# Shared expert of the last five groups moved behind the convolutions, last groups routed in smaller parts, output turned ahead of layer 1

## The chip, the cores and the metric

The kernel runs on one core of one Trainium2 chip. The core has five engines with a queue each: TensorE (PE, matmuls), VectorE (DVE), ScalarE (ACT), GpSimd (POOL) and SyncE (SP, which here only starts DMAs). They run beside each other and wait for one another by semaphores. The metric is the device time of one execution in microseconds. Of the kernel before, three runs took 1299.7, 1303.41 and 1303.58 us; the median is 1303.41.

## What is computed

x has the shape (128, 32, 512): 128 samples, 32 channels, 512 positions. Four convolutions along the positions, whose weights are scaled for each sample by its style and normalised, give h of the same shape. Its 128 x 32 rows of 512 are then 4096 tokens of width 512 for a mixture of 16 experts with a shared one; the result is added to x.

```
for i, typ in enumerate(('same', 'upsample', 'same', 'downsample')):
    s = style @ mod_w[i].T + mod_b[i]
    weight = SCALE * w[i] * s[:, None, :, None]
    weight = weight * rsqrt(sum(weight * weight, axis=(2, 3)) + EPS)
    h = conv(typ, h, weight) + b[i]        # blur behind 'upsample', ahead of 'downsample'

scores = sigmoid(h @ gate_w.T) + bias
topk_w, topk_idx = top_k(scores, 4)
topk_w = topk_w / (sum(topk_w) + 1e-20)
out = sum over the 4 chosen e: topk_w * (silu(h @ Wg[e].T) * (h @ Wu[e].T)) @ Wd[e].T
out = out + (silu(h @ Sg.T) * (h @ Su.T)) @ Sd.T     # shared expert
return x + out
```

`h` starts as x. gate_w has 16 rows; Wg, Wu, Wd have an inner width of 256, and so has the shared expert (Sg, Su, Sd).

## The kernel before, in words

The 4096 tokens are 32 groups of 128. Precision comes from hi and lo parts: every product is hi x hi and hi x lo (`hi_passes`, L214) and lo x hi (`lo_passes`, L221), so an operand is first copied as its hi part (ScalarE or VectorE) and then subtracted to give its lo part (VectorE).

*First part, the bodies.* `body(g)` runs on every engine, for g = 0 to 34 at most, those of g = 5 to 28 in a hardware loop of six turns with four bodies each (`u` is the place in the turn). TensorE's order in a body is: layer 0 of group g+1 (bank 0), layer 1 of group g (banks 1, 2), the turn (transpose) of the output rows of group g-2 (L1125, into bank 5), layer 3 of group g-1 (bank 3), the running counts of routing (L1144 to 1148, bank 7; they come in some bodies only), the shared expert's up matmuls (12 of 512 columns, bank 6), layer 2 of group g, the turn of z (L1078, bank 7), the router's logits (L1193, L1194, bank 4) and the shared expert's down matmuls (six, bank 5). The turned rows are copied as `xt_hi` by ScalarE (L560) and subtracted as `xt_lo` by VectorE (L890). Gate and product of the shared expert give `z` (ScalarE L573, VectorE L895, L896); its turned form is `zt_hi` (ScalarE L582) and `zt_lo` (VectorE L907); the output row `orow` is added to x on VectorE (L937) and written by SP.

*Routing.* VectorE sums the logits (L857), chooses four experts (L795 to 802), marks them in a mask (L807 to 820), adds the mask to the running counts (`settle`, L827 to 831), and works out each token's place in its expert's list (`places`, last instruction L844). This is done for four groups at a time in the loop, in three bodies: chosen at the end of one body, marked at the end of the next, settled and placed in the one behind. The last four groups (28 to 31) are routed one at a time. GpSimd then writes the list entries with indirect DMAs (`scatter`, L399, four for each group). In the loop it scatters the first of four groups at once and the rest behind a semaphore of a later body.

*Between the parts.* When the last scatter has landed, SP reads the lists back (L361), VectorE casts the token numbers (L994), GpSimd gathers the first rows (L428), and VectorE makes a table of jobs (L963 to 990). The first routed expert's weights are split into hi and lo here, too (ScalarE L500, VectorE L779).

*Second part, the jobs.* For every expert its list is worked off in jobs of 256 tokens: gathered rows are turned (L1225), up, gate, z, down (L1247 to 1265), scaled by the token's weight (L1030), and added to the output by an indirect DMA (L441). There are 69 of these.

What sets the order is code order on each engine and the semaphores; no scheduler moves instructions.

## Time and profile before

| | before |
|---|---|
| median of three runs | 1303.41 us |
| the profiled execution | 1299.99 us, its span 1298.3 us |
| TensorE busy | 1149.5 us, 89% |
| VectorE busy | 799.9 us, 62% |
| GpSimd busy | 536.4 us, 41% |
| ScalarE busy | 517.0 us, 40% |
| mean granted TensorE clock | 0.949 |

The span begins with the first instruction that the profiler records and ends with the last; the time is the device's for the whole execution. A steady body takes 14.67 us (turn of the output at 105.90, the next at 120.57). The bodies take the first 565 us or so, the jobs run from 628 to 1287 us. In a timeline row the number behind the start is the busy time, "x4" the number of like instructions merged into the row, and the bracket the idle time of the engine in front of it with what ended that.

### The profile page before, as it was taken

The page shows a single profiled execution, that of the slowest core. Times are in us where ns is not written, and L with a number is a line of the kernel's source. Part 1 is how long each engine was busy: PE and PEld are TensorE (multiplying, and loading weights), DVE is VectorE, ACT ScalarE, POOL GpSimd, SP SyncE. Part 2 cuts the span into 40 slices and gives each one's busy share as a digit, 9 for nine tenths or more (in the row PEclk, how much of TensorE's full clock was granted, in tenths as well). Part 3 has the DMA queues.
Part 4 walks back from the last instruction along what each step waited for, and adds up shares of the span by engine and source line. Part 5 has one row for each costly group of instructions (what it writes and reads, how often), then busy time and mean ns, then how long its engine had stood idle before and what let it go on. Part 6 is the DMA issues. An engine that isn't in the chain of part 4 may idle for free. (4 is left out here: it accounts for less than half of the span.)

```text
span 1298.3 us, 24748 instructions
## 1 busy us (share of the span) xinstructions
PE 1149.5 (89%) x7149; PEld 1011.4 (78%) x7150; DVE 799.9 (62%) x2043; ACT 517.0 (40%) x1245; POOL 536.4 (41%) x635
## 2 busy tenths in 40 slices
PE   4999797987969797862799999999999999999995
PEld 3778575776858575741699999999999899999995
DVE  8777575675747475754556565565656755555653
ACT  5766464554636454521223232332323432222321
POOL 1000313131130403154565665666565656665653
PEclk9999898998979898986799999999999999999998
DMA  6766354553635453410577667676766777666664
GB/s 226 196 151 151 90 134 109 130 125 101 151 77 137 106 132 94 110 46 25 146 147 153 121 112 157 113 158 114 148 121 151 160 155 154 121 107 114 109 111 76
DMA packets 140377, 163.58 MB, mean 126 GB/s; under 512 B 31456, under 2 KB 97088, under 8 KB 138816
## 3 DMA queue, kind: packets, MB, share of 16 engines
q0 software_dynamic: 35696, 74.34, 32.0%
q1 hardware_dynamic: 104320, 88.63, 25.4%
q10 hardware_dynamic: 336, 0.32, 0.1%
q8 instruction: 10, 0.16, 0.1%
q14 instruction: 15, 0.12, 0.0%
HBM read 74.58 MB, written 55.18 MB: 100 GB/s over the span
## 5 line engine op out<-in xcount | busy, mean ns | idle before, releaser
L399 POOL DMA_INDIRECT lists<-entry,place x128 | 126.2, 986 | 465.2 <-DVE place L844 348.1
L1247 PE MATMUL bank<-xt_hi,wup_hi 128*128 128x256 f32 x1104 | 278.2, 284 | 1.7 <-issue 1.7
L1247 PE MATMUL bank<-xt_hi,wup_lo 128*128 128x256 f32 x1104 | 277.9, 284 | 0.0
L441 POOL DMA_INDIRECT out_rows<-yb,sid x140 | 225.8, 1613 | 91.8 <-DVE yb L1030 67.7
L1247 PEld LDWEIGHTS bank<-xt_hi,wup_hi 128*128 128x128 f32 x1104 | 212.4, 192 | 6.1 <-issue 3.6
L1247 PEld LDWEIGHTS bank<-xt_hi,wup_lo 128*128 128x128 f32 x1104 | 212.7, 193 | 2.5
L526 ACT ACTIVATE t<-bank,cB,cA 128x256 f32<-128x256 f32 (+1 forms) x384 | 172.0, 534 | 102.0 <-PE bank L221 84.4
L428 POOL DMA_INDIRECT xg<-h_rows,gid x140 | 141.7, 1012 | 121.4 <-PE bank L1225 78.0
L1251 PE MATMUL bank<-xt_lo,wup_hi 128*128 128x256 f32 x1104 | 177.8, 283 | 0.0
L1251 PEld LDWEIGHTS bank<-xt_lo,wup_hi 128*128 128x128 f32 x1104 | 152.8, 192 | 0.0
L1030 DVE TENSOR_SCALAR yb<-bank,all_lists 128x512 f32<-128x512 f32 x138 | 99.9, 748 | 84.9 <-DMA out_rows<-yb,sid 50.8
L637 ACT ACTIVATE zt_hi<-z 128x256 fp32r<-128x256 f32 x138 | 57.6, 417 | 230.8 <-DVE z L1020 225.4
L633 ACT ACTIVATE sg<-bank 128x256 f32<-128x256 f32 x138 | 52.4, 380 | 213.9 <-PE bank L1251 198.1
L1263 PE MATMUL bank<-wdn_hi,zt_hi 128*128 128x512 f32 x276 | 115.0, 417 | 2.2 <-ACT zt_hi L637 2.1
L214 PE MATMUL bank<-x_hi,cwt_hi 128*128 128x512 f32 (+1 forms) x256 | 104.3, 411 | 8.5 <-ACT x_hi L520 6.9
L1265 PE MATMUL bank<-wdn_hi,zt_lo 128*128 128x512 f32 x276 | 108.7, 394 | 0.0
L1263 PE MATMUL bank<-wdn_lo,zt_hi 128*128 128x512 f32 x276 | 107.8, 391 | 0.0
L214 PE MATMUL bank<-x_hi,cwt_lo 128*128 128x512 f32 (+1 forms) x256 | 100.9, 394 | 0.0
L221 PE MATMUL bank<-x_lo,cwt_hi 128*128 128x512 f32 (+2 forms) x384 | 94.7, 354 | 3.3 <-DVE x_lo L709 3.3
L1001 DVE TENSOR_TENSOR xt_lo<-bank,xt_hi 128x512 fp32r<-128x512 f32 x140 | 90.3, 686 | 11.3 <-ACT xt_hi L620 7.0
L704 DVE TENSOR_TENSOR zt_lo<-z,zt_hi 128x256 fp32r<-128x256 f32 x138 | 58.6, 424 | 61.9 <-ACT zt_hi L637 55.2
L1020 DVE TENSOR_TENSOR z<-z,bank 128x256 f32<-128x256 f32 x138 | 58.2, 422 | 61.9 <-PE bank L1251 57.4
(203 smaller groups left out, 2105.5 us busy)
## 6 DMA issues: line engine op xcount, KB each, us to landing
x<-x1p SPq DMA_DIRECT2D x64, 384.0 KB
wraw<-in_Wup SPq DMA_DIRECT2D x11, 1024.0 KB
xraw<-in_xq SPq DMA_DIRECT2D x32, 260.0 KB, 2.7
xbase<-in_x SPq DMA_DIRECT2D x32, 256.0 KB
h_rows<-hrow SPq DMA_DIRECT2D x128, 64.0 KB
out_rows<-orow SPq DMA_DIRECT2D x32, 256.0 KB
x<-x1p SPq DMA_DIRECT2D x64, 127.0 KB
wdraw<-in_Wdn SPq DMA_DIRECT2D x11, 512.0 KB
```

The lines of the kernel that those rows point to most:

```text
L214: r = pe.matmul(dst, lhs[a if data_moves else 0], rhs[0 if data_moves else a], start=n == 0 and a == 0, stop=False)
L221: r = pe.matmul(dst, lhs[0 if data_moves else 1], rhs[1 if data_moves else 0], start=False, stop=last and n == len(terms) - 1)
L399: pool.indirect_dma_start(out=lists, out_offset=bass.IndirectOffsetOnAxis(ap=place[:, home, r, k:k + 1], axis=0), in_=entry[:, home, r, k, ...
L428: pool.indirect_dma_start(out=xg[:, u, :], out_offset=None, in_=h_rows, in_offset=bass.IndirectOffsetOnAxis(ap=gid[:, u:u + 1], axis=0)).t ...
L441: pool.indirect_dma_start(out=out, out_offset=bass.IndirectOffsetOnAxis(ap=sid[:, u:u + 1], axis=0), in_=yb[:, u, :], in_offset=None, comp ...
L526: r = act.activation(dst[:, n], src[:, n], ACT.Identity, scale=cA[:, l, bass.ds(g * NB + b, 1)], bias=cB[:, l, bass.ds(g * NB + b, 1)])
L1001: dve.tensor_tensor(xt[1][:, u].rearrange("p c t -> p (c t)"), bank[4 + u][:], xt[0][:, u].rearrange("p c t -> p (c t)").bitcast(F32), ALU ...
L1030: dve.tensor_scalar(yb[:, u, :], bank[6 + u][:], all_lists[:, bass.ds(at + u, 1), 1], None, ALU.mult).then_inc(S["b_y"], 1)
L1247: pe.matmul(dst, lhs[a], rhs[0], start=k == 0 and a == 0, stop=False)
L1251: r = pe.matmul(dst, lhs[0], rhs[1], start=False, stop=k == HC - 1)
L1263: pe.matmul(bank[6 + u][:], zt[0][:, u, c, :], wdn[b][a][:, c, :], start=c == 0 and a == 0, stop=False)
L1265: r = pe.matmul(bank[6 + u][:], zt[1][:, u, c, :], wdn[b][0][:, c, :], start=False, stop=c == IC - 1)
```

## The change

1. **Late shared experts.** `LATE = 5`: the bodies of g = 29 to 33 no longer hold the shared expert of groups 27 to 31. They still turn the output of these groups, into buffers that have come free (`turned_out`), and make their logits. Behind all bodies there are loops of `late_up`, `late_turn` and `late_down` on TensorE, `late_gate` and `late_z_in` on ScalarE, and `late_z`, `late_z_in` and `late_out` on VectorE, two groups in flight in two sets of banks.
2. **Routing of the last groups in smaller parts.** The hardware loop is one turn shorter (g = 5 to 24), bodies 25 to 33 are written out, and `ENDS` says how many groups are chosen, marked and settled in which body: groups 20 to 23 together as before, 24 and 25, 26 and 27, and the last four one by one. Group 31 is settled among the late work (`last_places`). Before, 24 to 27 were routed together.
3. **Lists.** GpSimd scatters each part when its places are ready, then loads the lists itself (before: SP); the cast of all token numbers goes, since GpSimd casts the two columns that a gather needs. The job table is made in two pieces inside the late loop on VectorE. The memset of `yb` moves from VectorE, between the lists and the first job, to GpSimd's start.
4. **The turn.** In every body the turn of group g-2's output stands between layer 0 and layer 1 on TensorE, into bank 4 (before: behind layer 1, into bank 5); `xt_hi` and `xt_lo` stand between the two halves of layer 1 on ScalarE and VectorE (before: behind both). The logits go to bank 0 (before: bank 4), so that layer 0 of the next body waits for VectorE's sum of them; this sum stands right behind `zt_lo` on VectorE.
5. **First routed expert's weights.** SP loads them in body 1 (before: 2), and ScalarE and VectorE split them in bodies 3 and 4 (before: behind the bodies).

The core of the diff. First the numbers that say when the last groups are routed (count, body in which they are chosen, marked, settled, buffer, seat), and the loop of bodies:

```
+    LATE = 5
+
+    FULL = ROUNDS - 1
+    F = FULL * R
+    ENDS = [(R, F + 1, F + 2, F + 3, 2, 0), (2, F + 4, F + 4, F + 5, 3, 0), (2, F + 5, F + 5, F + 6, 3, 2)]
+    ENDS += [(1, F + 6 + n, F + 6 + n, F + 7 + n, n % 2, 0) for n in range(R)]
...
-            with eng.Fori(0, ROUNDS - 1) as it:
+            with eng.Fori(0, FULL - 1) as it:
                 for u in range(R):
                     body(it * R + (R + 1 + u), it, u)
-            for g in range(LAST + 1, end):
+            for g in range(F + 1, end):
                 body(g, None, None)
```

TensorE's body:

```
                 if within(g, 0, G - 1):
+                    if within(g, 3, G + 1):
+                        pe.wait_ge(S["logit_ready"], g - 2)
                     layer0(g + 1)
+                if stage:
+
+                    pe.wait_ge(S["h_ready"], g - 1)
+                    if not (early and g == 2):
+                        pe.wait_ge(S["xt_lo"], g - 2)
+                    for c in range(HC):
+                        r = pe.transpose(bank[4][:, P * c:P * c + P], hrow[:, odd, c, :], ident[:])
+                    r.then_inc(S["xt_t"], 1)
                 if conv:
...
-                if stage:
-
-                    pe.wait_ge(S["h_ready"], g - 1)
-                    if not (early and g == 2):
-                        pe.wait_ge(S["o_ready"], g - 2)
-                    for c in range(HC):
-                        r = pe.transpose(bank[5][:, P * c:P * c + P], hrow[:, odd, c, :], ident[:])
-                    r.then_inc(S["xt_t"], 1)
```

VectorE's body (ScalarE's has `xt_hi` in the same place; both split the first routed expert's weights at the end of bodies 3 and 4):

```
+                for ph in range(2):
+                    if ph == 1 and stage:
+                        dve.wait_ge(S["xt_hi"], g - 1)
+                        hi, lo = [a.rearrange("p q (b c) -> p q b c", b=NB) for a in turned_out(g)]
+                        dve.tensor_tensor(lo, bank[4][:].rearrange("p (b q c) -> p q b c", b=NB, q=Q),
+                                          hi.bitcast(F32), ALU.subtract).then_inc(S["xt_lo"], 1)
+                    if conv:
                         dve.wait_ge(S["t2_ready"], g * 2 + (ph + 1))
...
                     if conv:
+                        if ph == 1 and shared:
+                            gathered()
...
-                if conv:
-                    gathered()
...
+                if early and g in (R - 1, R):
+                    for c in range(HC + IC):
+                        if c // 3 == g - (R - 1):
+                            weights_lo(1, 1, c)
```

TensorE behind the bodies:

```
+            def late_up(n):
+                if n < G - LATE + 2:
+                    pe.wait_ge(S["t3_ready"], 2 * G)
+                pe.wait_ge(S["z_ready"], n - 1)
+                terms = up(turned_out(n + 2), 0)
+                hi_passes(pe, bank[LATE_UP[n % 2]][:], terms)
+                lo_passes(pe, bank[LATE_UP[n % 2]][:], terms).then_inc(S["up_done"], 1)
...
+            late_up(G - LATE)
+            prefix(NUMBERS, 1)
+            for n in range(G - LATE + 1, G):
+                late_up(n)
+                late_turn(n - 1)
+                if n == G - LATE + 1:
+                    pe.wait_ge(S["pos_ready"], NUMBERS)
+                    pe.matmul(bank[7][:, 0:E], ones[:], mask[:, R], start=True, stop=True).then_inc(S["count_done"], 1)
+                late_down(n - 1)
+            late_turn(G - 1)
+            late_down(G - 1)
```

VectorE behind the bodies:

```
+            late_z(G - LATE)
+            last_places()
+            for n in range(G - LATE + 1, G):
+                late_z(n)
+                late_z_in(n - 1)
+                if n == G - LATE + 1:
+                    jobs_of_experts()
+                if n == G - LATE + 2:
+                    table_of_jobs()
+                late_out(n - 1)
+            late_z_in(G - 1)
+            late_out(G - 1)
```

GpSimd behind the loop:

```
-            pool.wait_ge(S["place_ready"], ROUNDS)
-            scatter(3, 0, "scattered")
-            for r in range(R):
-                if r:
-                    scatter(3, r, "scattered")
-                pool.wait_ge(S["place_ready"], ROUNDS + r + 1)
-                scatter(r % 2, 0, f"scattered{r % 2}")
...
+            full_round(FULL, FULL - 1)
+            for n, (many, _, _, _, home, seat) in enumerate(ENDS[1:]):
+                pool.wait_ge(S["place_ready"], FULL + 1 + n)
+                for r in range(many):
+                    scatter(home, seat + r, "scattered" if many > 1 else f"scattered{home}")
...
+            pool.dma_start(all_lists[:], lists.rearrange("(p n) w -> p n w", p=P)).then_inc(S["lists_loaded"], 16)
```

Three places show what stands in a row on an engine, before and after. The first is TensorE in a steady body of the loop, from the low passes of layer 0 to the end of layer 1; `cwt` are the convolutions' weights, `x_lo` is layer 0's input and `x` layer 1's. Before:

```order
L221 MATMUL bank<-x_lo,cwt_hi 128x512 [waits x0_lo]
L221 MATMUL bank<-x_lo,cwt_hi 128x512
L1111 REGISTER_ALU
L1116 REGISTER_ALU [waits t3_ready]
L214 MATMUL bank<-x,cwt_hi 128x512 [waits x1_stacked]
L214 MATMUL bank<-x,cwt_lo 128x512
L221 MATMUL bank<-x,cwt_hi 128x512
L214 MATMUL bank<-x,cwt_hi 128x512 [waits x1_stacked]
L214 MATMUL bank<-x,cwt_lo 128x512
L221 MATMUL bank<-x,cwt_hi 128x512
L1125 MATMUL bank<-ident,hrow 128x128 [waits o_ready,h_ready]
L1125 MATMUL bank<-ident,hrow 128x128 x3
```

After (here from the same low passes on):

```order
L229 MATMUL bank<-x_lo,cwt_hi 128x512 [waits x0_lo]
L229 MATMUL bank<-x_lo,cwt_hi 128x512
L1232 MATMUL bank<-ident,hrow 128x128 [waits xt_lo,h_ready]
L1232 MATMUL bank<-ident,hrow 128x128 x3
L1242 REGISTER_ALU
L1247 REGISTER_ALU [waits t3_ready]
L222 MATMUL bank<-x,cwt_hi 128x512 [waits x1_stacked]
L222 MATMUL bank<-x,cwt_lo 128x512
L229 MATMUL bank<-x,cwt_hi 128x512
L222 MATMUL bank<-x,cwt_hi 128x512 [waits x1_stacked]
L222 MATMUL bank<-x,cwt_lo 128x512
L229 MATMUL bank<-x,cwt_hi 128x512
```

The four transposes of `hrow` stand in front of the six matmuls of layer 1 and wait for `xt_lo` of the group before; they waited for its output row (`o_ready`) when they stood behind.

The second is TensorE's end of the first part. Before, the last shared expert's down matmuls, the last counts, and the first turn of gathered rows (`xg`):

```order
L214 MATMUL bank<-wdn_hi,zt_hi 128x512 [waits zt_hi]
L214 MATMUL bank<-wdn_lo,zt_hi 128x512
L214 MATMUL bank<-wdn_hi,zt_hi 128x512
L214 MATMUL bank<-wdn_lo,zt_hi 128x512
L221 MATMUL bank<-wdn_hi,zt_lo 128x512 [waits zt_lo]
L221 MATMUL bank<-wdn_hi,zt_lo 128x512
L1144 MATMUL bank<-mask,tri 128x16 [waits zt_lo,mask_ready]
L1148 MATMUL bank<-mask,ones 128x16
L1215 MATMUL bank<-mask,ones 128x16 [waits pos_ready]
L1225 MATMUL bank<-ident,xg 128x128 [waits o_ready,b_gathered0,w_lo]
L1225 MATMUL bank<-ident,xg 128x128 x3
```

After, one step of the late loop: the low passes of up for group 28, the turn of z and the down matmuls of group 27, and the first up matmul of group 29, whose input was put into `x1p`:

```order
L229 MATMUL bank<-wup_hi,x_lo 128x512 x4
L1171 MATMUL bank<-ident,z 128x128 [waits z_ready,zt_lo,logit_ready]
L1171 MATMUL bank<-ident,z 128x128
L1353 MATMUL bank<-mask,ones 128x16 [waits pos_ready]
L222 MATMUL bank<-wdn_hi,zt_hi 128x512 [waits zt_hi,o_ready,h_ready]
L222 MATMUL bank<-wdn_lo,zt_hi 128x512
L222 MATMUL bank<-wdn_hi,zt_hi 128x512
L222 MATMUL bank<-wdn_lo,zt_hi 128x512
L229 MATMUL bank<-wdn_hi,zt_lo 128x512 [waits zt_lo]
L229 MATMUL bank<-wdn_hi,zt_lo 128x512
L222 MATMUL bank<-wup_hi,x1p 128x512 [waits z_ready]
```

The count of all masks (L1353) has moved into the first step of the late loop, and behind a group's down matmuls stands the next group's up instead of the gathered rows.

The third is VectorE at the same end. Before, the last group's output row, counts, places, and the start of the job table (`cnt`):

```order
L907 TENSOR_TENSOR zt_lo<-bank,zt_hi 128x256 [waits zt_hi]
L937 TENSOR_TENSOR orow<-xbase,bank 128x512 [waits o_written1,base_loaded1,down_done]
L830 TENSOR_TENSOR mask<-mask 128x16 [waits prefix_done]
L831 TENSOR_TENSOR pos<-bank,region 128x16
L837 TENSOR_TENSOR hotpos<-hot,pos 128x64 [waits pos_ready]
L838 TENSOR_REDUCE key<-hotpos 128x4 [waits dve_step]
L839 CAST key_i<-key 128x4 [waits dve_step]
L841 TENSOR_SCALAR lane_i<-key_i 128x4 [waits dve_step]
L842 TENSOR_SCALAR col_i<-key_i 128x4
L844 ISA place<-lane_i,col_i 128x8 [waits dve_step]
L963 COPY cnt<-bank 128x15 [waits count_done]
L965 TENSOR_SCALAR cnt<-bank 128x1
```

After, from the instruction behind the places of the last group on:

```order
L1023 TENSOR_TENSOR z<-sg,bank 128x256 [waits sg_ready]
L1024 TENSOR_TENSOR z<-z,bank 128x256 [waits dve_step]
L1028 TENSOR_TENSOR zt_lo<-bank,zt_hi 128x256 [waits zt_hi]
L1047 COPY cnt<-bank 128x15 [waits count_done]
L1049 TENSOR_SCALAR cnt<-bank 128x1
L1050 TENSOR_TENSOR over<-cnt,thresh 128x256 [waits dve_step]
L1051 TENSOR_TENSOR spread<-before,over 128x272 [waits dve_step]
L1052 TENSOR_REDUCE njobs<-over 128x16
L1053 TENSOR_REDUCE rank<-spread 128x17 [waits dve_step]
L1054 TENSOR_TENSOR spread<-before,njobs 128x272
L1055 TENSOR_REDUCE job<-spread 128x17 [waits dve_step]
L1035 TENSOR_TENSOR orow<-xbase,bank 128x512 [waits o_written1,base_loaded1,down_done]
```

The places of group 31 and the first piece of the job table (L1047 to 1055) now stand ahead of the output row of group 27 (L1035), with `z` of group 28 (L1023, L1024) and `zt_lo` of group 27 (L1028) between them; before, places and table came behind the output row of group 31.

## Rows read from the trace of the kernel before

**Rows 1.** Busy time by stretch; the first line names the columns.

```profile
core 0: us, PE busy (x) PEld busy (x) DVE busy (x) ACT busy (x) POOL busy (x), PEclk, DMA share, GB/s
30.00:137.00 107.00, 104.33 (x537) 85.32 (x538) 81.15 (x244) 71.17 (x178) 0.13 (x1) 1.00 0.64 160
137.00:516.00 379.00, 315.15 (x1575) 254.08 (x1574) 237.76 (x742) 191.62 (x482) 91.02 (x92) 0.91 0.47 115
...
567.00:600.00 33.00, 17.11 (x71) 12.29 (x69) 12.06 (x65) 7.18 (x17) 18.23 (x19) 0.71 0.08 22
600.00:628.00 28.00, 2.39 (x9) 1.52 (x9) 14.02 (x42) 1.19 (x2) 13.02 (x16) 0.50 0.30 104
628.00:1287.00 659.00, 653.45 (x4692) 613.80 (x4692) 394.25 (x750) 205.84 (x474) 400.82 (x483) 1.00 0.68 131
```

**Rows 2.** Timeline: shared expert in two steady bodies (start, busy, engine, line, operation).

```profile
108.91 0.47 PE L214 MATMUL bank<-wup_hi,xt_hi 128*128 128x512 f32 x1 [0.28 <-ACT xt_hi L560]
...
110.60 0.39 PE L214 MATMUL bank<-wup_lo,xt_hi 128*128 128x512 f32 x1
...
111.00 0.76 PEld L221 LDWEIGHTS bank<-wup_hi,xt_lo 128*128 128x128 f32 x4 [0.44 <-DVE xt_lo L890]
...
130.95 0.42 DVE L907 TENSOR_TENSOR zt_lo<-bank,zt_hi 128x256 fp32r<-128x256 f32 x1
...
131.91 0.62 PE L221 MATMUL bank<-wdn_hi,zt_lo 128*128 128x512 f32 x2
```

**Rows 3.** Timeline: the stall of one turn of the loop.

```profile
494.91 1.16 POOL L399 DMA_INDIRECT lists<-entry,place  x1 [38.29 <-DVE place L844]
...
502.67 0.38 PE L1078 MATMUL bank<-ident,z 128*128 128x128 f32 x2
...
512.30 0.38 ACT L582 ACTIVATE zt_hi<-bank 128x256 fp32r<-128x256 f32 x1 [7.43 <-remote]
...
512.73 0.80 PE L214 MATMUL bank<-wdn_hi,zt_hi 128*128 128x512 f32 x1 [8.88 <-ACT zt_hi L582]
```

**Rows 4.** Groups by line: busy us, mean ns, idle before and its releaser.

```profile
L399 POOL DMA_INDIRECT lists<-entry,place x128 | 126.2, 986 | 465.2 <-DVE place L844 348.1 <-DVE x_lo L704 82.6 <-issue 34.4
...
L937 DVE TENSOR_TENSOR orow<-xbase,bank 128x512 f32<-128x512 f32 x32 | 21.8, 681 | 8.4 <-remote 4.9 <-PE bank L221 3.4
...
L896 DVE TENSOR_TENSOR z<-z,bank 128x256 f32<-128x256 f32 x32 | 13.5, 421 | 1.1
```

**Rows 5.** Timeline: VectorE's bodies 29 and 32, scatters of the tail.

```profile
519.09 0.43 DVE L721 CAST x1p<-t 128x512 fp32r<-128x512 f32 x1 [2.52 <-ACT t L526]
...
551.93 0.97 POOL L399 DMA_INDIRECT lists<-entry,place  x1 [23.58 <-DVE place L844]
...
568.01 0.68 DVE L890 TENSOR_TENSOR xt_lo<-bank,xt_hi 128x512 fp32r<-128x512 f32 x1
...
610.63 0.96 POOL L399 DMA_INDIRECT lists<-entry,place  x1 [0.30 <-issue]
```

**Rows 6.** Timeline: the tail beside the scatters.

```profile
573.88 0.16 DVE L844 CUSTOM_DVE_ANT_0 place<-lane_i,col_i 128x8 uint16<-128x8 uint16 x1 [0.18 <-issue]
...
574.78 0.38 ACT L582 ACTIVATE zt_hi<-bank 128x256 fp32r<-128x256 f32 x1 [1.69 <-remote]
...
575.88 0.16 DVE L820 TENSOR_SCALAR tok<-tok 128x4 f32<-128x4 f32 x1
...
587.62 0.60 ACT L560 ACTIVATE xt_hi<-bank 128x512 fp32r<-128x512 f32 x1 [12.46 <-remote]
...
605.25 1.25 POOL L399 DMA_INDIRECT lists<-entry,place  x1 [0.30 <-issue]
```

**Rows 7.** Timeline: from the lists to the first job.

```profile
620.95 1.08 PE L1225 MATMUL bank<-ident,xg 128*128 128x128 f32 x4 [20.76 <-issue]
...
625.28 1.11 PE L1225 MATMUL bank<-ident,xg 128*128 128x128 f32 x4 [3.25 <-DMA xg<-h_rows,gid]
...
628.06 0.58 PE L1247 MATMUL bank<-xt_hi,wup_hi 128*128 128x256 f32 x1 [1.67 <-issue]
```

More of the change, by code:

```diff
@@ L1140, in body @@
                 if many:
-                    pe.wait_ge(S["mask_ready"], number)
-                    pe.wait_ge(S["zt_lo"], g - 2)
-                    pe.matmul(bank[7][:, 0:many * E], tri[:], mask[:, 0:many], start=True, stop=False)
-                    for r in range(many):
-                        if r:
-                            pe.matmul(bank[7][:, r * E:many * E], ones[:], mask[:, 0:many - r], start=False, stop=False)
-                        ins = pe.matmul(bank[7][:, r * E:r * E + E], ones[:], mask[:, R], start=False, stop=r == many - 1)
-                    ins.then_inc(S["prefix_done"], 1)
-                if stage:
+                    pe.wait_ge(S["zt_lo"], min(g - 2, G - LATE) if early else g - 2)
+                    prefix(number, many)
+                if is_late(g):
+                    pe.wait_ge(S["xt_hi"], g - 1)
+                    pe.wait_ge(S["xt_lo"], g - 1)
+                    logits(g)
+                if shared:
                     if early and g == 2:
```

318 lines of the change are left out of this document (196 added, 122 removed).

## The prediction

> **What bounds the kernel now.** I read the stage table first (busy time of every engine by stretch), then the timeline of one steady body of the loop, then the timeline around the long gaps, then that of the stretch between the last convolution and the first routed job. The table shows four stages [rows 1]. From 137 to 516 us (the loop of bodies) TensorE works 315.15 of 379 us; from 628 to 1287 us (routed jobs) 653.45 of 659, so that stage is full, and nothing of it is changed. Between them it works 17.11 of 33 us (567 to 600) and 2.39 of 28 (600 to 628), at a granted clock of 0.71 and 0.50: there lies time that the change can take.
>
> In a steady body TensorE is nearly full and waits at two places for the shared expert's input [rows 2]: the first up matmul (108.91) has 0.28 us idle before it, ended by ScalarE's xt_hi; the weight load of the low passes (111.00) has 0.44 us, ended by VectorE's xt_lo.
>
> The loop's other loss is a stall [rows 3]. Twelve list scatters on GpSimd start at 494.91; at one each 1.27 us they end near 510. The turn of z is done at 503.05, yet ScalarE's copy, which waits for it alone, starts at 512.30, 7.43 us of it booked as "remote", and TensorE's down matmul follows at 512.73 after 8.88 us idle. The work was done; the signal of it came late. Six bodies show this gap, all with such a burst.
>
> In the tail the scatters are the chain. The first scatter of groups 24 to 31 starts at 551.93, the last at 610.63 and ends at 611.6 [rows 5]. Only then can the lists be read: first turn of gathered rows 620.95, second 625.28, first job matmul 628.06 [rows 7].
>
> **The change part by part.** All sums are in the times of the profiled execution (1299.99 us; the three runs lie at 1299.7, 1303.41 and 1303.58, their median 3.4 above it).
>
> *The turn in front of layer 1.* It issues the same four transposes; TensorE gains nothing by the move itself. The copies xt_hi and xt_lo now lie between the halves of layer 1 and are done before up is reached. What goes: 0.28 us idle before the first up matmul; before the low passes, a matmul at its neighbours' spacing (two in 0.62 us, 0.39 long: 0.23 apart) would stand at 110.83 and stands at 111.00, so 0.15 [rows 2]. That is 0.43 us a body. Bodies g = 2 to 28 are 27; in the six with a stall the restart is set by the burst's end, so 21 count: 21 x 0.43 = 9 us. Bounds: 0 (the wait turns up elsewhere) and 27 x 0.48 = 13. What is late next: layer 1's second half is evacuated behind the two copies, some 0.7 us later, and layer 2 needs it only behind the up matmuls (12 x 0.23 = 2.8 us). The logits move into the bank of layer 0, so the next layer 0, and with it all of TensorE, waits for VectorE's sum of the logits, now issued right behind zt_lo. zt_lo ends at 131.37, the sum is a small instruction of some 0.2 us, and the down matmuls last to 132.53 with the next matmul due at 132.37: some 0.5 us to spare [rows 2]. I take -9.
>
> *Weights of the first routed expert.* Six copies on ScalarE and six subtractions on VectorE (512 columns each, as the output row's 0.68 us [rows 4]) leave the tail for bodies 3 and 4. TensorE works 104.33 of 107 us there, VectorE 81.15 [rows 1]; VectorE's 4.1 us go into its 25.85 free ones. Cost 0; without that cover 4.
>
> *Bodies 29 to 31 without the shared expert.* VectorE loses z (two of 0.42), zt_lo (0.42) and the output row (0.68), 1.94 us a body [rows 2, 4]; TensorE loses 18 matmuls, 4.2 us. VectorE begins these bodies at 519.09 and ends them at 568.01, 48.9 us in all [rows 5]. Bound by VectorE they lose 5.8, bound by TensorE 12.6. Bursts of eight scatters now run in bodies 30 and 31 (from 530 and 547), where before only four stood, and twelve cost 8.9 us [rows 3]: up to 4 us each may come back. I take -5.3, nearest to VectorE's rows; bounds -12.6 and +2.
>
> *Routing in smaller parts.* Groups 24 and 25 get their places at the end of body 29 (530), 26 and 27 at that of body 30 (547), 28 at that of body 31, before body 32 begins at 568.0 - 5.3 = 562.7 (561), then 29 at 567, 30 at 573 and 31 at 579: bodies 32 and 33 hold only a turn, its copies, the logits and a routing of some 3 us, since the last place of one group (573.88) and the end of the next one's mark (576.04) are 2.2 apart [rows 6] and logits and sigmoid come in front. Of the four last scatters, at 1.27 us (0.99 busy [rows 4] and 0.3 issue), the last ends at 579 + 1 + 5 = 585, not at 611.6. GpSimd loads the lists itself, in its queue behind the last scatter; the cast of all ids goes. At the distance of before (611.6 to 620.95, 9.35 us) gathered rows can be turned at 594. On SP the late output rows now stand behind all bodies; only the first scatter-add waits for these.
>
> *The late shared experts.* They begin on TensorE when body 33's logits are done, about 571 (two bodies of some 4 us from 562.7). Up of group 27 takes 2.8; then the mask of group 31 is waited for (the 3 us above), so up of 28 begins at 576. From there each group is up 2.8, turn 0.4, ScalarE's copy 0.4, down 1.4 and handoffs, 5.4 us: 5 x 5.4 = 27, end 603. From the second turn to the first job matmul are 2.8 us [rows 7]: first job at 606, not 628.06. The job table runs on VectorE beside it. Bounds: 597 (5 x 4.2 us with no handoff shown, behind the lists' 594) and 624 (below).
>
> *Sum:* -9 in the loop, 606 - 628.06 = -22 behind it (with the 5.3), jobs and end unchanged: 1299.99 - 31 = 1269 for an execution like the profiled one. Two of the runs of before lie 3.5 above it, so I forecast 1271.
>
> **The rivals.**
>
> *The loop gains nothing* (0.2). A steady body may be held by VectorE's chain as well. VectorE's 237.76 of 379 us [rows 1] speak against it. Only the 22 us stay: 1278, reported 1280.
>
> *The late chain starves* (0.14). Late TensorE work is one handoff after another, and scatters run beside it until 585. In the burst of sixteen that began at 566.9, ScalarE waited 1.69 us ("remote") before 574.78, and 12.46 before 587.62 [rows 6]; that stretch had a clock of 0.71 [rows 1]. If each group takes 9 us (4.2 at half clock is 8.4, and a handoff), the first job stands at 576 + 45 + 3 = 624: 4 us here and 9 in the loop, 1287, reported 1289. Against it: bursts of four have pauses. The Trainium skill ("TensorE: Matmul & The Clock Gate", Part 1, "What's actually happening") has an idle TensorE run at 1.2 GHz; the trace agrees, with 0.50 in the emptiest stretch [rows 1], and that speaks for this case.
>
> *VectorE holds up the scatters* (0.04). The late groups' VectorE work stands beside the last scatters. One of them took 1.25 us beside the table work [rows 6], 0.26 over the mean; on all 16 late ones 4.2 us, inside the 9 us (594 to 603) by which the lists are ahead. At twice the spacing, 16 x 1.27 = 20 us, it shows as +11: 1280, reported 1282. The Trainium skill ("SBUF — State Buffer", "SBUF: two separate sides", and the section behind it on bandwidth) says that VectorE in a two-port mode keeps GpSimd from writing descriptors, 620 ns becoming 3100; by that the 16 would take 40 us more, and nothing be gained. The mean of 0.99 us over all 128 [rows 4] does not bear it out.
>
> *Slower: layer 0 waits for the logits' sum* (0.08). If VectorE comes to the sum late, TensorE waits in every body, at bank 0. Break-even is 31 / 28 = 1.1 us a body beyond the 0.5; at 1.8 us, as when a hi copy and its subtraction and one more stand in front, 28 x 1.8 = 50: 1319, reported 1321.
>
> *The stalls shrink* (0.06). With the copies moved, the handoff that a burst holds back may be another, with less behind it. Half of 5 x 8.9 gone gives 1249.
>
> **How the numbers follow.** Forecast 0.48, its own range 1260 to 1280; rivals 0.2, 0.14, 0.04, 0.08, 0.06. A measurement here tells 0.3% (3.9 us) from no change: 1299.5 to 1307.3. Faster: all but the slower case and the worst of the starved one, 0.86; within 0.3%, 0.06; slower, 0.08. The range leaves out the slower case and the end of the shrunken stalls: 1254 to 1291.
>
> **What would show it.** Right: no idle before the up matmuls; a steady body 0.43 us shorter; the stalls still there, five in the loop and one behind it; last scatter ending near 576 (585 less the loop's 9), first job matmul near 597, late up to late up 5.4 us; jobs 659 us. Wrong: idle in front of layer 0 that VectorE's sum ends (slower); late up matmuls 0.4 us apart or ScalarE waiting several us "remote" there (starved); scatters over 1.6 us apart in the tail (held up).

## The result

The changed kernel takes 1280.23 us (median of 8 runs, 1276.0 to 1283.06) against 1301.96 us for the kernel before (8 runs, 1299.41 to 1304.39): a ratio of 0.983, interval 0.981 to 0.985. That is 21.7 us less. The prediction named 1271 us and a range of 1254 to 1291, so the time lies in the range and the sign is right, but only two thirds of the 31 us came. The profiled execution of after took 1281.86 us (span 1280.1), 18.1 us less than that of before, and these 18.1 are what the traces can be asked about.

Stage table of after (columns as in [rows 1]; the last bodies run to 574, the late shared experts to 605, then the jobs):

```profile
30.00:137.00 107.00, 105.65 (x554) 89.08 (x555) 87.81 (x256) 76.91 (x190) 3.13 (x3) 1.00 0.67 165
137.00:510.00 373.00, 307.00 (x1565) 257.69 (x1564) 234.59 (x734) 188.62 (x476) 87.88 (x89) 0.89 0.47 116
553.00:574.40 21.40, 12.73 (x51) 9.75 (x50) 12.15 (x72) 4.14 (x11) 9.66 (x10) 0.68 0.06 13
574.40:605.00 30.60, 23.53 (x100) 17.43 (x99) 18.24 (x56) 4.49 (x12) 8.92 (x11) 0.93 0.32 104
605.00:632.00 27.00, 25.20 (x161) 23.33 (x162) 13.16 (x25) 8.63 (x19) 14.07 (x17) 0.89 0.70 174
632.00:1266.00 634.00, 629.65 (x4533) 590.98 (x4531) 380.00 (x723) 197.68 (x455) 386.58 (x467) 1.00 0.68 132
```

From the last bodies (553) to the first job (605) TensorE is still not full: 12.73 of 21.40 us and 23.53 of 30.60, at a granted clock of 0.68 and 0.93. The first jobs, 605 to 632, have 25.20 of 27 us at 0.89; before, the stage of the jobs was full from its start (653.45 of 659 us at 1.00).

Where the 18.1 us are, by landmarks on TensorE: the turn of the output rows in bodies 8, 24, 29 and 32, and the first job matmul. Up to body 31 the turn now stands six matmuls (1.4 us) earlier in its body; the fourth column is cleared of that. Each column is one profile.

| stretch | before | after | change, cleared | forecast |
|---|---|---|---|---|
| start to the turn of body 8 | 135.18 | 130.00 | -3.8 | |
| body 8 to 24, four turns of the loop | 285.97 | 288.38 | +2.4 | |
| body 24 to 29 | 97.47 | 91.49 | -6.0 | -9 for these three |
| body 29 to 32 | 46.39 | 43.10 | -4.7 | -5.3 |
| body 32 to the first job matmul | 63.05 | 52.18 | -10.9 | -16.7 |
| first job matmul to the end | 670.22 | 675.01 | +4.8 | 0 |

**The loop.** Groups of instructions by line (busy us, mean ns, then the idle time in front and what ended it). Before, the first up matmul, the first down matmul and the copy of z that down waits for:

```profile
L214 PE MATMUL bank<-wup_hi,xt_hi 128*128 128x512 f32 x128 | 53.4, 417 | 11.3 <-ACT xt_hi L560 5.4 <-issue 5.2
...
L214 PE MATMUL bank<-wdn_hi,zt_hi 128*128 128x512 f32 x64 | 32.9, 513 | 62.4 <-ACT zt_hi L582 60.1 <-issue 2.3
...
L582 ACT ACTIVATE zt_hi<-bank 128x256 fp32r<-128x256 f32 x32 | 12.3, 383 | 73.6 <-remote 46.2 <-PE bank L1078 27.4
```

After:

```profile
L222 PE MATMUL bank<-wup_hi,xt_hi 128*128 128x512 f32 x116 | 47.1, 406 | 0.0
...
L222 PE MATMUL bank<-wdn_hi,zt_hi 128*128 128x512 f32 x64 | 32.7, 511 | 70.4 <-ACT zt_hi L622 65.4 <-issue 2.6 <-ACT zt_hi L664 1.9
...
L622 ACT ACTIVATE zt_hi<-bank 128x256 fp32r<-128x256 f32 x27 | 10.3, 383 | 68.5 <-remote 53.9 <-PE bank L1171 14.6
...
L433 POOL DMA_INDIRECT lists<-entry,place x128 | 126.2, 986 | 436.2 <-DVE place L899 313.5 <-DVE x_lo L759 74.0 <-issue 48.7
```

The 11.3 us of idle time in front of the up matmuls have gone, all of it. In front of the down matmuls 62.4 have become 70.4, and ScalarE's "remote" in front of zt_hi 53.9 instead of 46.2, in ten places instead of seven. One turn of the loop in the timeline shows which:

```profile
133.07 1.16 POOL L433 DMA_INDIRECT lists<-entry,place  x1 [112.23 <-DVE place L899]
...
139.92 0.38 PE L1171 MATMUL bank<-ident,z 128*128 128x128 f32 x2
...
150.47 0.38 ACT L622 ACTIVATE zt_hi<-bank 128x256 fp32r<-128x256 f32 x1 [7.42 <-remote]
...
150.90 0.79 PE L222 MATMUL bank<-wdn_hi,zt_hi 128*128 128x512 f32 x1 [9.80 <-ACT zt_hi L622]
...
162.40 0.97 POOL L433 DMA_INDIRECT lists<-entry,place  x1 [14.12 <-DVE x_lo L759]
...
165.03 0.38 PE L1171 MATMUL bank<-ident,z 128*128 128x128 f32 x2
...
168.21 0.38 ACT L622 ACTIVATE zt_hi<-bank 128x256 fp32r<-128x256 f32 x1 [3.53 <-remote]
...
168.64 0.80 PE L222 MATMUL bank<-wdn_hi,zt_hi 128*128 128x512 f32 x1 [2.43 <-ACT zt_hi L622]
```

The stall of [rows 3] is there, 9.80 us instead of 8.88: TensorE arrives sooner, the end is set by the burst. A second one is new. The 16 scatters of a round run as twelve and, behind a semaphore of the next body, four; these last four start at 162.40, the turn of z follows at 165.03, and ScalarE's copy waits until 168.21, 1.0 us behind the end of the last scatter (166.21 + 0.97). Before, the same four ran from 165.64 and TensorE turned z at 169.76, as they ended. Behind such gaps TensorE runs slower:

```profile
150.90:155.12 4.22, 4.22 (x12) 3.32 (x13) 3.03 (x10) 0.86 (x2) 0.00 (x0) 0.65 0.00 0
...
170.00:173.93 3.93, 3.93 (x10) 2.88 (x9) 3.19 (x18) 0.00 (x0) 0.00 (x0) 0.50 0.10 39
```

The granted clock is 0.65 behind the first gap and 0.50 (1.2 GHz) behind the second, where matmuls start 0.43 us apart instead of 0.23. Before, the stretch from these down matmuls to the next turn of the output had 1.00 in two of the four turns of the loop and 0.71 in the other two; now it has 0.50 to 0.62 in all four. So a body without scatters lasts 13.84 to 14.2 us (14.6 to 14.7 before), but a turn of the loop, 72.1 us on average, is no shorter than before (71.5).

**Behind the loop.** The last two bodies and the late chain:

```profile
554.13 1.02 ACT L564 ACTIVATE t<-bank,cB,cA 128x256 f32<-128x256 f32 x2 [3.00 <-PE bank L229]
...
556.13 0.47 PE L222 MATMUL bank<-x_hi,cwt_hi 128*128 128x512 f32 x1 [2.46 <-DVE x_hi L986]
...
560.24 0.69 DVE L939 TENSOR_TENSOR x<-bank,x 128x512 fp32r<-128x512 f32 x1
...
561.03 0.48 PE L1213 MATMUL bank<-gwt,x 128*128 128x32 f32 x3 [0.99 <-issue]
...
565.47 0.17 PE L1195 MATMUL bank<-mask,tri 128*128 128x16 bf16 x1 [2.90 <-issue]
...
566.85 0.17 DVE L872 COPY entry<-tok 128x4 f32<-128x4 f32 x1 [1.48 <-DMA lists<-entry,place]
...
567.20 0.68 DVE L939 TENSOR_TENSOR xt_lo<-bank,xt_hi 128x512 fp32r<-128x512 f32 x1
...
567.99 0.79 PE L1213 MATMUL bank<-gwt,xt_hi 128*128 128x32 f32 x3 [2.31 <-issue]
...
569.68 0.77 PE L222 MATMUL bank<-wup_hi,xt_hi 128*128 128x512 f32 x1
...
574.44 0.51 PE L222 MATMUL bank<-wup_hi,x_hi 128*128 128x512 f32 x1
...
602.34 1.06 PE L1366 MATMUL bank<-ident,xg 128*128 128x128 f32 x8 [0.87 <-DVE orow L1035]
...
605.14 0.57 PE L1388 MATMUL bank<-xt_hi,wup_hi 128*128 128x256 f32 x1 [1.74 <-issue]
```

TensorE waits 2.46, 0.99, 2.90 and 2.31 us there, and the up of group 27 starts at 569.68 (the forecast's 571 less the loop's 9 is 562). The two bodies differ. Body 32 (turn at 552.96) still holds layer 3 of group 31. Layer 2's last matmul ends at 553.17, ScalarE starts on its output at 554.13 (1.6 us behind the end of a burst of eight scatters), VectorE's x_hi follows, and TensorE, which has only its turn left meanwhile, waits 2.46 us. It works on layer 3 from 556.13 to 559.92, at a granted clock of 0.56. Only the 0.99 us behind that is a wait for xt_lo (`x` at 560.24). In body 33 (turn at 561.91) VectorE sets the pace: the mask, for which the counts wait 2.90 us, and xt_lo (567.20), for which the logits wait 2.31, come at the end of its routing, and the list entries in front of xt_lo wait another 1.48 us for a scatter that still reads their buffer. The late chain itself runs from 574.44 to 601.47.

**The first jobs.** Three queues as the jobs begin:

```profile
604.40 0.18 POOL L511 COPY sid_next<-pad_i 128x2 int32<-128x2 int32 x1 [12.04 <-DMA out_rows<-orow]
...
604.51 0.36 SPq L386 DMA_DIRECT2D wraw<-in_Wup  x1
...
609.58 0.97 POOL L465 DMA_INDIRECT xg<-h_rows,gid  x1 [0.92 <-POOL gid L501]
...
625.97 0.47 PE L1404 MATMUL bank<-wdn_hi,zt_hi 128*128 128x512 f32 x1 [1.59 <-ACT zt_hi L692]
```

GpSimd has waited 12.04 us for the late output rows before it goes on, and gathers the second job's rows 4.4 us behind the first job matmul (before: at 626.69, 1.4 us ahead of it). SP loads the second expert's weights 0.6 us ahead of the first job (before: 619.19, 9 us ahead). Job 3 begins 34.85 us behind job 0, before 30.50; from then on jobs last 9.4 us in both.

### The profile page after: what moved, and what is told of

Read it like the earlier page. It is cut to its first block and busy times, and to the rows that moved or that the text cites. A ratio compares the mean times of both kernels' runs of the same rounds, so it can differ in the third digit from the quotient of the medians.

```text
span 1280.1 us, 24525 instructions
## 1 busy us (share of the span) xinstructions
PE 1150.2 (90%) x7149; PEld 1024.9 (80%) x7150; DVE 800.9 (63%) x2060; ACT 516.3 (40%) x1246; POOL 537.3 (42%) x637
## 5 line engine op out<-in xcount | busy, mean ns | idle before, releaser
L564 ACT ACTIVATE t<-bank,cB,cA 128x256 f32<-128x256 f32 (+1 forms) x384 | 176.3, 535 | 139.8 <-PE bank L229 96.7
L1404 PE MATMUL bank<-wdn_hi,zt_hi 128*128 128x512 f32 x276 | 115.1, 417 | 3.8 <-ACT zt_hi L692 3.8
L229 PE MATMUL bank<-x_lo,cwt_hi 128*128 128x512 f32 (+2 forms) x384 | 98.6, 365 | 3.3 <-DVE x_lo L764 3.3
L222 PE MATMUL bank<-wdn_hi,zt_hi 128*128 128x512 f32 x64 | 32.7, 511 | 70.4 <-ACT zt_hi L622 65.4
```

The lines of the kernel that those rows point to most:

```text
L222: r = pe.matmul(dst, lhs[a if data_moves else 0], rhs[0 if data_moves else a], start=n == 0 and a == 0, stop=False)
L229: r = pe.matmul(dst, lhs[0 if data_moves else 1], rhs[1 if data_moves else 0], start=False, stop=last and n == len(terms) - 1)
L564: r = act.activation(dst[:, n], src[:, n], ACT.Identity, scale=cA[:, l, bass.ds(g * NB + b, 1)], bias=cB[:, l, bass.ds(g * NB + b, 1)])
L1404: pe.matmul(bank[6 + u][:], zt[0][:, u, c, :], wdn[b][a][:, c, :], start=c == 0 and a == 0, stop=False)
```

## Experiments

The chips differ: the kernel before took 1295.4 us beside the first four, 1301.3 beside the next four, 1292.7 beside three and 1301.1 beside the last, so ratios to it are compared, and stretches of the profiles. One kernel's stalls differ from run to run: the changed loop, body 8 to 24, took 288.4, 288.1, 283.4 and 277.1 us in four profiles. (In the last of these the loop's first burst of twelve cost gaps of 1.2 and 3.1 us instead of 9.7.)

**The turn back behind layer 1.** On TensorE, ScalarE and VectorE:

```
                     layer0(g + 1)
-                if stage:
-
-                    pe.wait_ge(S["h_ready"], g - 1)
...
                 if conv:
...
+                if stage:
+
+                    pe.wait_ge(S["h_ready"], g - 1)
...
                 if within(g, 1, G + 1):
```

> The changed kernel, but the output's turn on TensorE and its two copies stand behind layer 1 again, as before the change; banks, late experts and the rest stay. If the move is worth what the prediction gave it (0.43 us in each of 21 bodies), this comes to 1280 + 9 = 1289 us and the stretch from the turn of body 8 to that of body 24 grows from 288.4 to about 295 us. If, as the trace of after reads, the loop gives the gain back at the third burst of scatters (gap of 2.4 us and half clock behind it), only the bodies ahead of the loop and the last round lose: some 1284 us, and body 8 to body 24 falls to about 286.

1284.74 us, 0.9926 (0.9895 to 0.9957). The stalls read as the second theory has it: five of 8.6 to 8.7 us, and no gap of two us behind the third burst. Body 8 to 24 takes 285.3, not 295, inside the spread of the loop with the move (277.1 to 288.4): in the loop as it stands the move is worth nothing that these profiles can tell. By the ratio the kernel loses more than that theory gave it: 0.9926 against 0.9797 to 0.983 is 9 to 13 thousandths, some 12 to 17 us. In the profiles 3 to 4 of these lie ahead of the loop and some 2 in the round behind it; what the rest is one profile cannot tell, since the changed kernel's own runs beside the next set spread from 1269.7 to 1284.2.

**The last four scatters of a round behind z.**

```
-                    if r == 1 or r == R - 1:
+                    if r == 1 or (r == R - 1 and number is FULL):
                         pool.wait_ge(S["x2_ready"], it * (4 * R) + 4 * (R + 4 + r // 2) + 4)
+                    elif r == R - 1:
+                        pool.wait_ge(S["zt_lo"], it * R + 8)
```

> The changed kernel, but in the loop the last four scatters of a round wait for zt_lo of that body instead of its layer 2 input, so that they start some 6 us later, behind the turn of z. If TensorE's signals are held until about 1 us behind the last scatter, the gap of 2.4 us before down and the half clock behind it go in five turns: 5 x 4.4 = 22 us, 1258 us. If the same four scatters only hold the next signal (the output's turn, so that up waits), half of it: 1270. If VectorE bounds these bodies, nothing: 1280.

1258.41 us, 0.9713 (0.9678 to 0.9748). By the ratios that is 11 to 15 us less than the changed kernel; that the time itself meets the 1258 of the forecast is chance, since this chip ran the kernel before in 1295.4 us. Body 8 to 24 takes 270.1 us instead of 277 to 288; the gaps of 2.4 us are gone, those of some 9.5 stay.

**All 16 scatters spread.**

```
                 for r in range(R):
-                    if r == 1 or r == R - 1:
-                        pool.wait_ge(S["x2_ready"], it * (4 * R) + 4 * (R + 4 + r // 2) + 4)
-                    scatter(2, r, "scattered")
+                    for k in range(TOPK):
+                        if r * TOPK + k == 4:
+                            pool.wait_ge(S["zt_lo"], it * R + 7)
+                        if r * TOPK + k == 10:
+...
+                            pool.wait_ge(S["zt_lo"], it * R + 8)
+                        scatter(2, r, "scattered", (k,))
```

> The changed kernel, but a round's 16 scatters run as 4 (when the places are ready), 6 (behind zt_lo of that body) and 6 (behind zt_lo of the next) instead of 12 and 4. If the stall is the wait for the end of a long burst that lies over the turn of z, both gaps go: 6 x 9.7 + 5 x 4.4 = 80, less some 1.5 us for each burst of six that holds up the output's turn: 1280 - 64 = 1216 us, no gap over 3 us before down in the loop. If each scatter costs TensorE the same wherever it stands (traffic, not a place), 1275 to 1280.

1208.34 us, 0.9335 (0.9303 to 0.9367): 60 to 65 us below the changed kernel by the ratios (0.9797 and 0.983). Body 8 to 24 takes 237.3 us. The same 128 scatters run; their groups and TensorE's by line:

```profile
L222 PE MATMUL bank<-wdn_hi,zt_hi 128*128 128x512 f32 x64 | 27.7, 433 | 3.1 <-ACT zt_hi L670 1.9 <-issue 0.6 <-DVE orow L1041 0.6
...
L433 POOL DMA_INDIRECT lists<-entry,place x128 | 128.1, 1001 | 363.8 <-DVE place L905 258.6 <-DVE zt_lo L972 65.9 <-issue 36.9
```

The idle time in front of the down matmuls is 3.1 us instead of 70.4, at 1001 ns a scatter instead of 986. In each window of six about 1 us of TensorE's time is idle, at another handoff, layer 3's output, whose signal is late now; the two bodies that hold such a window last 15.6 and 15.7 us instead of 13.8 to 14.2:

```profile
148.38 0.97 POOL L433 DMA_INDIRECT lists<-entry,place  x1 [0.30 <-issue]
...
150.97 1.50 ACT L570 ACTIVATE hrow<-bank,cB,cA 128x128 f32<-128x128 f32 x4 [3.25 <-remote]
...
152.62 0.24 PE L222 MATMUL bank<-x_hi,cwt_hi 128*128 128x4 f32 x1 [0.99 <-ACT hrow L570]
```

So it is the handoff over which a burst lies that costs, not the scatters as such. The signals of TensorE that were held longest came 0.9 to 2.2 us behind the burst's last scatter. Bursts were made shorter and put elsewhere at once here; which of the two did how much was not taken apart.

**The two waits ahead of the jobs.** TensorE waits for the late output rows in front of its first job, and SP loads the second expert earlier:

```
             pool.wait_ge(S["table_ready"], 1)
-            pool.wait_ge(S["o_written0"], 16 * (G // 2))
-            pool.wait_ge(S["o_written1"], 16 * (G // 2))
...
+            pe.wait_ge(S["o_written0"], 16 * (G // 2))
+            pe.wait_ge(S["o_written1"], 16 * (G // 2))
...
+                if n == G - LATE + 1:
+                    sp.wait_ge(S["table_ready"], 1)
+                    sp.wait_ge(S["w_lo"], 2 * (HC + IC))
+                    load_expert(sp.value_load(table[0:1, 1:2, 0], min_val=0, max_val=E - 1))
```

> The changed kernel, but TensorE instead of GpSimd waits for the late output rows ahead of the first job, and SP loads the second routed expert's weights as soon as the job table is there, not behind the last output rows. If the 4.3 us that the first three jobs lose against before come from these two queues, 1276 us, and job 4 starts 39.9 us behind job 0 as before, not 44.2. If they come from elsewhere (clock, half-full pipeline), 1280 and 44.

1268.1 us, 0.9799 (0.976 to 0.9838). The changed kernel has 0.983 and, in the next run, 0.9797, so the time shows no gain. The profile does, where it was expected: job 4 starts 40.24 us behind job 0, and from the first job matmul to the end it takes 670.25 us, as before the change (670.22), instead of 675.01 (672.6 in the next run's profile). So the two queues together are what the first jobs had lost. But the first job matmul now comes 54.8 us behind the turn of body 32, not 52.2 (54.1 in the next run's profile).

**The changed kernel on the chip of the next three.**

> The changed kernel itself, as the measure for its neighbours on this chip. 0.983 of the kernel before, some 1275 to 1282 us; the stretch from the turn of body 8 to that of body 24 has taken 283.4 and 288.4 us in two profiles of the same loop code, so it should lie there again.

1278.5 us, 0.9797 (0.9743 to 0.9851); body 8 to 24: 288.1.

**Spread and waits together.**

> The spread scatters (4, 6, 6) and the two moved waits ahead of the jobs together. If their gains add (0.9335 of before for the one, the first three jobs' 4 us for the other), 4 us under the spread kernel: 0.930 of before, some 1204 to 1211 us. If the gather of the second job hangs on something else as soon as the lists come earlier, no better than the spread kernel.

1212.55 us, 0.930 (0.9277 to 0.9324). That is the number of the first theory, but the interval overlaps that of the spread kernel (0.9303 to 0.9367), so it does not show that the gains add. In the profiles the jobs take 671.5 us instead of 676.0, and from the turn of body 32 to the first job matmul 55.5 instead of 51.0: the loaded weights cost elsewhere what they gained:

```profile
526.44 0.35 SPq L386 DMA_DIRECT2D wraw<-in_Wup  x1
...
528.08 0.67 SPq L394 DMA_DIRECT2D xbase<-in_x  x1
...
535.84 0.69 DVE L1042 TENSOR_TENSOR orow<-xbase,bank 128x512 f32<-128x512 f32 x1 [3.40 <-DMA xbase<-in_x]
...
536.67 1.94 PE L1373 MATMUL bank<-ident,xg 128*128 128x128 f32 x8 [2.92 <-DVE orow L1042]
```

The last block of x (528.08) now stands behind the weights on SP's queue, and the last output row waits 3.40 us for it.

**Spread, the turn back.** The edits of the third and the first experiment.

> The spread scatters, with the turn and its copies behind layer 1 again. If the turn's move saves TensorE 0.43 us in every body without a stall (the prediction's term) and only the scatter stalls had eaten it, all 27 bodies show it now: 12 us more than the spread kernel, 0.943 of before, and body 8 to body 24 grows from 237.3 to 244. If VectorE or ScalarE bounds the bodies without a stall, the same 237 and 0.934.

1228.86 us, 0.9431 (0.9412 to 0.9451), and 244.5 us from body 8 to 24, as the first theory has it. With the stalls out of the way the move is worth 7.2 us in 16 bodies, 0.45 each on average, and 0.0096 of the whole, 12.5 us. But the mean hides two sizes. The four bodies of a turn from body 8 on last 14.69, 15.61, 15.77 and 15.04 us here, and 13.87, 15.55, 15.71 and 14.20 with the turn in front: the move is worth 0.8 us in the first and the last, and 0.06 in the two that hold a burst of six. That 12.5 us shared out over 27 bodies is 0.46 is no more than chance either: in the profiles some 8 us of the difference lie between body 29 and body 32.

**Logits ahead of the counts.** On TensorE `logits(g)` stands ahead of `prefix(number, many)` in the bodies without a shared expert, and on VectorE their sum ahead of `settle`.

> The spread scatters and the moved waits, and in the bodies without a shared expert the logits stand ahead of the routing counts on TensorE (and their sum ahead of the settling on VectorE). If bodies 32 and 33 take 8 to 9 us each, not 4, because TensorE's logits stand behind a wait for the mask of the group before (2.9 us before the counts, 2.3 behind them in the profile of after), this saves 3 to 6 us of the stretch from the turn of body 32 to the gathered rows' turn (48 to 50 us). If VectorE's serial routing is the bound whatever the order, nothing.

1210.12 us, 0.9302 (0.9278 to 0.9325): nothing. The two waits became one:

```profile
496.42 0.68 DVE L946 TENSOR_TENSOR xt_lo<-bank,xt_hi 128x512 fp32r<-128x512 f32 x1
...
497.20 0.79 PE L1220 MATMUL bank<-gwt,xt_hi 128*128 128x32 f32 x3 [5.38 <-issue]
```

TensorE waits 5.38 us for xt_lo, which VectorE reaches at 496.42, behind its routing.

**VectorE's order too.** The same, with the second expert's weights loaded one group later on SP, and on VectorE the routing of bodies 31 and 32 behind the next body's xt_lo (of the edit only the latter):

```
+                if early and g in (G, G + 1):
+                    routing(g - 1, settled(g - 1, None, None))
```

> The spread scatters; TensorE's wait for the late output rows; the second expert's weights loaded behind the last block of x on SP's queue (where they had delayed the last output row by some 3 us); logits ahead of the routing counts; and on VectorE the low part of the next group's turned output ahead of the routing of bodies 31 and 32 instead of behind it. If VectorE's order (routing of 3 to 4 us ahead of xt_lo) is what made bodies 32 and 33 take 8 to 9 us, the stretch from the turn of body 32 to the gathered rows' turn falls from 48 to about 43 us, and the kernel comes to 0.924 of before, 4 to 8 us under the one with spread scatters and the first form of the two waits (0.930). If the routing chain itself (mask, counts, places of one group after the other) is the bound, 0.930 again.

1213.89 us, 0.9393 (0.9353 to 0.9434): slower than 0.930 by 9 thousandths, clear of both intervals. Body 33 shrinks to 5.05 us, as the first theory says; body 32 stays at 7.9, with 2.8 us of idle time in front of layer 3. Then the scatters close up:

```profile
491.86 0.97 POOL L436 DMA_INDIRECT lists<-entry,place  x1 [2.20 <-issue]
...
503.40 0.38 PE L1181 MATMUL bank<-ident,z 128*128 128x128 f32 x2
...
510.36 0.38 ACT L671 ACTIVATE zt_hi<-bank 128x256 fp32r<-128x256 f32 x1 [1.04 <-remote]
...
510.89 0.76 PE L222 MATMUL bank<-wdn_hi,zt_hi 128*128 128x512 f32 x1 [7.10 <-ACT zt_hi L671]
```

Eleven scatters follow each other from 491.86 to 505.6, four more from 506.84. The turn of z at 503.40 lies in them, ScalarE's copy starts 6.6 us behind its end, and down has 7.10 us in front of it. The gain has turned into the loop's old stall: from the turn of body 32 to that of the gathered rows it takes 52.0 us, not the 43 of the first theory.

**The kernel before, spread.** The third experiment's edit in the kernel before.

> The kernel before, with nothing but the scatters of each loop round spread as 4, 6 and 6. If the stalls of both kernels have the same cause, it gains as the changed one did (0.983 to 0.934, 63 us): 0.949 to 0.953, some 1237 us, and the changed kernel with spread scatters stays 20 us below it, of which 12 are the turn's move. If the long stall is tied to the changed order of the copies, less than 40 us.

1233.22 us, 0.9541 (0.9501 to 0.958), 243.3 us from body 8 to 24. The stall has the same cause in both kernels; without it the change is worth 0.0206 of before (0.9541 to 0.9335), 27 us, or 20 to 34 by the two intervals.

**Three late groups.** `LATE = 3`.

> The changed kernel with three late groups instead of five. If the late chain on TensorE (27 us, ending 8 us behind the gathered rows) sets the first job, two groups less take 10.6 us off it and put 3.5 us into each of bodies 29 and 30: 3 us faster than the changed kernel, 0.979 of before. If the lists come last then (scatters 7 us later), 3 us slower: 0.985.

1261.63 us, 0.9749 (0.9692 to 0.9807). From the turn of body 29 to that of the gathered rows 85.2 us, against 92.5 and 95.4 in the two profiles with five: 7 to 10 us less, more than expected. The gathered rows are last now:

```profile
582.27 1.08 PE L1366 MATMUL bank<-ident,xg 128*128 128x128 f32 x4 [3.42 <-DMA xg<-h_rows,gid]
```

Part of the ratio is not this edit's: the loop, untouched, took 277.1 us in this profile.

**The pieces that gained.** Spread scatters, the wait on TensorE, the weights loaded one group later, three late groups.

> The pieces that gained, together: scatters spread as 4, 6 and 6, TensorE's wait for the late output rows, the second expert's weights loaded behind the last block of x, and three late groups instead of five. If the late chain is too long by the two groups whatever the loop does (10 us less from the turn of body 29 to the gathered rows' turn in the profile with three late groups), 10 us under the kernel with spread scatters and the two waits: 0.922 of before, some 1200 us. If the lists come last as soon as TensorE is early, 0.928 to 0.930.

1207.64 us, 0.9286 (0.926 to 0.9312): not told apart from 0.930, so the second theory. TensorE waits for the gather instead:

```profile
522.79 0.35 SPq L386 DMA_DIRECT2D wraw<-in_Wup  x1
...
523.41 0.97 POOL L474 DMA_INDIRECT xg<-h_rows,gid  x1 [0.30 <-issue]
...
527.75 1.08 PE L1373 MATMUL bank<-ident,xg 128*128 128x128 f32 x4 [4.25 <-DMA xg<-h_rows,gid]
...
532.02 1.12 PE L1373 MATMUL bank<-ident,xg 128*128 128x128 f32 x4 [3.19 <-DMA xg<-h_rows,gid]
```

The second block of rows, issued at 523.41, is there only at 532; the weights are in flight beside it, and whether they hold it up was not tried.

## Why the prediction was right, and where not

*What bounds, and the sign.* Right: most of the gain, 15.6 of 18.1 us, lies between body 29 and the first job, where the late chain and the lists were to give it. No run took these two apart; the one with three late groups changes the first alone.

*The turn, 0.43 us a body.* Two steps failed here. The first is the size. In bodies without scatters the move is worth 0.5 to 0.8 us (14.67 to 13.84), up to twice the term. The prediction counted 0.28 us of idle time from the modelled end of the matmul before; by the distance of starts, layer 3's low passes lost 0.41 us there (1.16 to 0.75 us, from the body with its turn at 105.90 before to that with its turn at 102.01 after), the first up matmul 0.07, and what was put at 0.15 around up's low passes was 0.29 (0.40 to 0.23 and 1.03 to 0.91). In bodies with a burst of six the move is worth 0.06. That the mean over both, 0.45, is near 0.43 is luck.

The second is "in the six with a stall the restart is set by the burst's end, so 21 count". The prediction asked which bodies keep their gain, and left out that a faster TensorE comes to other bursts at another time. The round's last four scatters had ended as z was turned; now they lie over it, for 2.4 us and the clock behind (0.50 in the table above), in the body that follows each stall. In four turns of the loop that gave back more than was gained, +2.4 us; 9.8 came from the bodies ahead of these and behind them. The +2.4 is one profile against one: with the other three profiles of the changed loop, from other chips, it would be +2.1, -2.6 and -8.9. That the sum (-7.4) is near -9 is not the mechanism as told.

*First expert's weights.* Cost 0, right: bodies 3 and 4, which hold the split, take 13.85 and 13.84 us, those behind them 13.83 and 13.84.

*Bodies 29 to 31.* -5.3, measured -4.7, but not as told, 1.94 us a body less what bursts take back. Body 29 alone fell from 15.55 to 11.40 us, by what TensorE's 18 matmuls were put at; bodies 30 and 31 take 15.59 and, cleared, 14.7 against 15.48 and 15.37, with 4.1 and 3.6 us of TensorE's waits in front of the counts and the logits. The sum is near by luck.

*"Two bodies of some 4 us".* The largest miss: 9.0 and 7.8 us (turn 552.96, turn 561.91, up 569.68). "Bodies 32 and 33 hold only a turn, its copies, the logits and a routing" leaves out layer 3 of group 31, which body 32 still holds: 2.46 us of waiting for its input and 3.79 us of matmuls at 0.56 of the clock. In body 33 the estimate left out what stands in front of xt_lo on VectorE: places and marks, 3.3 us a group (562.1 to 565.4 for one), which the prediction had priced for the scatters alone, and the 1.48 us for the list's buffer. So late work and last scatter (583.3, forecast 576) are 7 to 8 us late. The two experiments on order agree: on TensorE it changes nothing; on VectorE it takes body 33 from 7.8 to 5.05 us and leaves body 32 at 7.9.

*The late chain.* The sum is right: 27 us were forecast, and 574.44 to 601.47 is 27.0. The step of 5.4 us a group is not: from up to up it takes 4.8, 7.4, 6.2 and 5.7 us, and 7.8 from the last up to the end. The rival of the starved chain came true for its first groups: the up matmuls of group 27 (569.68 to 574.40) start 0.43 us apart at a clock of 0.58, and the first down matmul (579.75) has 2.00 us idle before it.

*Jobs unchanged.* Wrong by 4.8 us, and told of neither queue: "only the first scatter-add waits for these" was right of SP, but the instruction that waits holds GpSimd, and the next gather stands behind it. With both waits moved the profile has before's 670.2 us again.

*The port.* 986 ns a scatter over all 128, before and after [rows 4]; the longest of after took 1.17 us. The Trainium skill ("SBUF — State Buffer", "SBUF: two separate sides") has VectorE keep GpSimd from writing descriptors in a two-port mode; with late work on VectorE beside 16 scatters no run here shows it.

*Layer 0's wait.* Not seen: no idle time in front of it that VectorE's sum ends.

Sum of what was forecast and what came, in the profiles: -9, -5.3, -16.7, 0 against -7.4, -4.7, -10.9, +4.8.

## What to carry to other kernels

Where an engine waits for signals that another one's bursts hold up, a faster path is worth only what the next burst leaves of it: place the bursts first (right behind the handoff that they would hold), then shorten the path. When a piece of a chain is moved, list first what each body still holds, and count the time of every engine that the chain passes through, not that of the fullest alone. A wait that is moved onto a queue counts with all that is queued behind it; here one on GpSimd and a late load on SP cost the first jobs 4.8 us in the profile.

## What was not expected of the hardware

While GpSimd issues indirect DMAs one after the other (0.97 us each, 1.27 apart), TensorE's signals arrive late. In the burst that began at 133.07, one nearly 4 us into it came at once (up_done at 136.87, ScalarE at 136.90), one at 138.30 came 3.7 us late (142.02), one at 140.30 came 10.2 late, 2.2 us behind the burst's end. It is not a fixed time: in the profile with three late groups the same signal at the same place of such a burst came 1.6 us late (139.91 to 141.49). Bursts of four cost a body 0 to 2.4 us of idle time, bursts of six about 1, and bursts of twelve mostly 8.6 to 9.8. Signals of ScalarE and VectorE came promptly, as two cases show: in the burst at 133.07 ScalarE's copy ends at 143.04 and VectorE goes on at 143.10; before, 15 us into a burst of sixteen, VectorE's output row ends at 581.91 and TensorE goes on at 582.06. The ends of matmuls are modelled in the profile, but TensorE had started later matmuls by then. What holds the signal is not settled by these runs. Spread, the same scatters made the kernel before 4.6% faster by a change to one loop of GpSimd, more than twice what the whole change had brought.
